# Four node-sum additions of a chunk placed behind the next chunk's first q-k product

## The edit

In the dot passes alone (`step_dot`) the additions of pairs 0 to 3 of a chunk no longer stand at the end of the step that weighs the chunk. They stand in the next step, behind the `multiply` of the first batch and ahead of `runs`. The node tiles' numbers, which were read into registers once for `fix` and the additions, are now read once for each. What is added, its order and its waits stay.

```diff
                 if chunk(f):
                     multiply(4 * f)
+                if chunk(d):
+                    tiles = e.node_tiles(nc, dve, 2 * d)
+                    dve.wait_ge(fixed, d + 1)
+                    for n in range(4):
+                        add(8 * d + n, tiles[n])
                 if chunk(c):
                     runs(c)
...
                 if chunk(c):
                     weigh(2 * c)
-                    tiles = e.node_tiles(nc, dve, 2 * c)
-                    fix(c, tiles[0])
+                    first_tile = e.node_tiles(nc, dve, 2 * c)[0]
+                    fix(c, first_tile)
                     weigh(2 * c + 1)
-                    dve.wait_ge(fixed, c + 1)
-                    for n in range(4):
-                        add(8 * c + n, tiles[n])
```

## The program it belongs to

```python
for l in range(2):
    xn = _layernorm(h, ln1_g[l], ln1_b[l])
    q = (xn @ wq[l] + bq[l]).reshape(n, 8, 32)       # k and v alike
    scores = jnp.einsum('ehd,ehd->eh', q[dst], k[src]) * scale
    m = jax.ops.segment_max(scores, dst, num_segments=n)
    ex = jnp.exp(scores - m[dst])
    z = jax.ops.segment_sum(ex, dst, num_segments=n)
    attn = ex / z[dst]
    agg = jax.ops.segment_sum(attn[:, :, None] * v[src], dst, num_segments=n)
    h = h + agg.reshape(n, 256) @ wo[l] + bo[l]
    ...                                              # norm and feed-forward
```

## The kernel as it stood

| | before |
|---|---|
| median of 3 runs | 5597.12 us (5595.05 to 5604.28) |
| the profiled execution's span | 5598.0 us |
| TensorE busy over the span | 3837.7 us (69%) |
| VectorE busy | 3567.2 us (64%) |
| ScalarE busy | 1691.0 us (30%) |
| GpSimd busy | 2922.7 us (52%) |

### One profiled run, no edit

One profiled execution on the slowest core, in us unless ns is written; L12 is line 12 of the kernel. 1 busy time (PEld: TensorE's weight loads), 2 busy tenths in 40 slices (PEclk: granted clock), 3 DMA queues, 4 the chain that ended last, 5 costly groups with the idle time before them and its releaser, 6 DMA issues. The chain is left out here.

```text
span 5598.0 us, 59687 instructions
## 1 busy us (share of the span) xinstructions
PE 3837.7 (69%) x16239; PEld 2931.1 (52%) x16239; DVE 3567.2 (64%) x6753; ACT 1691.0 (30%) x3460; POOL 2922.7 (52%) x2898
## 2 busy tenths in 40 slices
PE   1666577774887888656777758877777496955551
PEld 0565266662446677434555538655555384444441
DVE  8998655556775777667888862478888622132226
ACT  0001622222772222124555523345554232200000
POOL 3686677776776777304666600056666000077771
PEclk9756766666996777778999979989999798977775
DMA  1243244452113555426777730167777302333333
GB/s 46 55 99 69 44 134 133 130 120 49 18 9 106 137 136 136 84 81 189 203 200 201 193 85 16 64 202 200 199 200 190 84 1 75 145 107 106 105 104 45
DMA packets 280732, 629.94 MB, mean 113 GB/s; under 512 B 70604, under 2 KB 125232, under 8 KB 277296
## 3 DMA queue, kind: packets, MB, share of 16 engines
q0 software_dynamic: 159168, 436.21, 31.2%
q1 hardware_dynamic: 121328, 190.89, 10.6%
HBM read 560.35 MB, written 65.91 MB: 112 GB/s over the span
## 5 line engine op out<-in xcount | busy, mean ns | idle before, releaser
L1001 PE MATMUL edge_sums<-edge_rows,edge_hot 128*128 128x272 f32 (+2 forms) x3712 | 1277.6, 511 | 694.7 <-issue 254.0
L934 POOL DMA_INDIRECT edge_rows<-kv_rows,dst_index x928 | 878.3, 946 | 1160.4 <-POOLq L89 417.9
L1001 PEld LDWEIGHTS edge_sums<-edge_rows,edge_hot 128*128 128x128 f32 x3712 | 939.2, 261 | 964.2 <-issue 337.2
L934 POOL DMA_INDIRECT edge_rows<-rel_rows,dst_other_index x464 | 438.8, 946 | 694.8 <-ACTq L89 553.8
L934 POOL DMA_INDIRECT begun_rows<-xl_rows,dst_index x464 | 450.8, 971 | 193.2 <-issue 130.7
L934 POOL DMA_INDIRECT edge_rows<-rows,src_index x464 | 438.9, 946 | 164.1 <-issue 131.6
L203 POOL DMA_INDIRECT table_src<-src_src_stage_all x333 | 414.4, 1244 | 155.2 <-issue 100.1
L1270 PE MATMUL edge_own_rows<-dst_x,edge_hot_t 128*128 x1856 | 457.2, 391 | 37.7 <-ACT edge_hot_t L965 22.6
L1011 DVE TENSOR_TENSOR l_acc<-l_acc,edge_sums 128x258 f32 (+1 forms) x464 | 197.8, 426 | 396.5 <-PE edge_sums L1001 383.9
L1270 PEld LDWEIGHTS edge_own_rows<-dst_x,edge_hot_t 128*128 128x128 f32 x1856 | 351.2, 194 | 106.1 <-issue 53.5
L1011 DVE TENSOR_TENSOR last_acc<-last_acc,edge_sums 128x256 f32 x232 | 97.7, 421 | 429.8 <-PE edge_sums L1001 429.5
(11 more groups left out here) (436 smaller groups left out, 6552.0 us busy)
## 6 DMA issues: line engine op xcount, KB each, us to landing
edge_where<-local_dst SPq DMA_DIRECT2D x174, 256.0 KB, 3.5
dst_rank_keys<-in_dst SPq DMA_DIRECT2D x85, 312.5 KB, 3.4
rel_rows<-proj_out SPq DMA_DIRECT2D x25, 1024.0 KB, 3.8
edge_where<-local_src SPq DMA_DIRECT2D x58, 256.0 KB, 3.4
edge_rows<-kv_rows,dst_index POOLq DMA_INDIRECT x928, 3.8
kv_rows<-proj_out SPq DMA_DIRECT2D x50, 260.0 KB, 2.0
edge_rows<-rows,src_index POOLq DMA_INDIRECT x464, 2.8
begun_rows<-xl_rows,dst_index POOLq DMA_INDIRECT x464, 2.8
```

The source lines that it names most:

```text
L934: pool.indirect_dma_start(out=self.rows[:, h * U + b, 0:self.width], out_offset=None, in_=self.source[:, :], in_offset=bass.IndirectOffset ...
L1001: last = nc.tensor.matmul(sums[p % len(sums)][:, 0:width], self.hot[s % 2][:, 2 * (p % 4) + i, :], self.half(s)[:, 2 * (p % 4) + i, first: ...
```

## A guess before measuring

VectorE was taken to set the pace in the two dot passes, busy 122.24 of 140 us. Saving 58 x 0.52 = 30 us, with possibly more from the clock, it predicted 5563 us, range 5530 to 5590.

## Measured

The kernel needs nearly the same time, 0.14% less.

| | before | after |
|---|---|---|
| median of 20 runs each | 5596.38 us (5592.98 to 5604.28) | 5589.09 us (5584.65 to 5595.18) |
| the profiled execution's span | 5598.0 us | 5582.8 us |
| time ratio, 95% interval | | 0.9986 (0.9980 to 0.9993) |

The kernel became 7 us faster, 0.14%. That is real, but a quarter of the 30 us that the sum gave.

The account below looks back on a forecast made before the run.

Parts of the forecast that it names:

- the sum: In the two dot passes, 0.52 us saved in each of 58 chunks: 58 x 0.52 = 30 us.
- That the product would fit into the wait for the pair sums: The 1.22 us product runs from 2822.6 to 2823.8, inside VectorE's 2.2 us wait per chunk; the fourth addition still starts at 2825.98.
- That only about half of it is kept, since the second product then waits for the expansion: Second product starts at 2827.8 in place of 2828.33, after TensorE's expansion; about 0.5 of 1.2 us a chunk is kept.
- That the fourth pair isn't held up and that the second reading of the tile numbers costs nothing: First addition is stored by about 2824.3, before the fourth pair starts near 2824.9; the second reading hides under the product.
- That the saving can be multiplied by 58: Each of the 58 chunks in the dot passes saves the same 0.52 us, 30 us in all.
- a shorter chunk might spare some pairs the low stretch: Pairs start at the low clock; sparing some of them that stretch gains more, up to 1.2 us a chunk or 70 us.
- The way to a slower kernel: Low clock on the expansion before the second product: 1.89 us more, net 1.4 us a chunk, 5676 us; chance of slower 0.07.

## Looking back

### Why the prediction was wrong

The main cause: the half microsecond that the new order saves in a chunk was taken back by TensorE's clock, which in 27 of 50 chunks fell 1.0 to 2.1 us ahead of the pairs and stayed low about twice as long, so that the four pairs took 6.3 to 6.8 us instead of 5.4 to 5.6. The kernel went from 5596.38 to 5589.09 us, where 5563 was forecast. The forecast range ended at 5590, so the time lies just inside it. That is luck: no mechanism of the prediction leads there, and only a chance of 0.14 had been given to a change within 0.2%. The sum gave 30 us; the prediction shows no working for the other 4 us or so of its forecast.

- **That the product would fit into the wait for the pair sums** was right. VectorE's wait for them fell from 128.2 to 79.3 us over both passes, and the product starts as soon as VectorE has weighed the chunk's second half.
- **That only about half of it is kept, since the second product then waits for the expansion** was right. That wait is 0.50 us, and a chunk whose clock is as low as before (0.79 in the 8 us around the pairs' start) lasts 23.36 us, 0.53 us less than the 23.89 of such a chunk before; 0.52 was forecast.
- **That the fourth pair isn't held up and that the second reading of the tile numbers costs nothing** was right while the low clock lies on the pairs: they took 5.62 us in a short chunk, 5.60 before, and the first addition follows the product at once. With the pairs at the full clock the first half of it is false, as below.
- **That the saving can be multiplied by 58** was the step that failed. It took the pairs' 5.60 us as fixed, and so the time at which the fourth addition can start. The clock entered the forecast only as a gain: a shorter chunk might spare some pairs the low stretch. That came in two of 50 chunks (22.96 us), and the opposite in 27. Of the first 25 chunks of each pass, 23 are short (23.41 us in the mean) and 27 long (24.17 us), and in the long ones the granted clock around the start of the pairs is 0.57. The two kinds nearly cancel: the mean chunk went from 23.93 to 23.82 us, and 58 times 0.11 is 6 us.
- **The way to a slower kernel**, that the low clock comes to lie on the expansion the second product waits for, was the right thing to fear at the wrong place. The expansion took 1.89 us in short and long chunks alike; the low clock lay longer on the pairs, which run ahead of that expansion on TensorE and so delay it.

That the clock and not a new wait took the gain is shown by the chunks themselves: in a chunk of 23.36 us and in one of 24.25 us the second product waits alike for the expansion (0.50 and 0.49 us), while the pairs take 5.62 and 6.50 us. Holding the clock at full agrees. With 13 unused matmuls in TensorE's idle stretch ahead of the pairs the granted clock in the first pass is 1.00, the two kinds of chunk are gone, and the kernel before takes 5520.36 us and the changed one 5540.71 us. No gain of the new order is left, because there is no wait to fill: the pairs take 4.07 us in place of 5.60, and VectorE's wait for them in 570 us of the first pass falls from 47.5 to 5.3 us. A cost of it is left: the fourth pair waits 1.00 us for the first addition, which stands behind the product, and a chunk lasts 22.98 us in place of 22.55.

The idea that each chunk is simply held at 23.89 us by the clock didn't survive. An unused VectorE addition of a third of a microsecond in each chunk made the kernel before 25 us slower, more than its own 58 x 0.36 = 21 us, because 8 of 50 chunks got a longer low stretch; in the changed kernel it cost 6 us, as long chunks fell from 27 to 11 of 50. So which chunks meet the longer low stretch changes with the length of the chunk; why a given chunk meets it stays open, and these runs do not let one compute it ahead.

The Trainium skill, page "TensorE: Matmul & The Clock Gate", section "HAM oscillation — how this bites in real kernels", describes a loop whose idle wait before each burst of matmuls lets the clock fall, so that every burst starts at half speed. This trace agrees in the main: the pairs follow 3.99 us of idle TensorE, and the clock around their start is 0.79 or 0.57, against 1.00 where the idle stretch is filled. It differs in that not every burst starts slow: in a short chunk of the changed kernel the pairs started at the full clock, which fell 1.3 us behind their start.

The same page, section "Part 1: The HAM clock gate (the "warmup" mystery)", adds that the window of the activity monitor that sets the clock is free-running and isn't reset when a kernel starts. That would explain why chunks of one length meet the low stretch at different places; no run here isolates it.

### What to carry to other kernels

Before work is moved into a wait, ask why the wait is there: this one was there because matmuls behind an idle stretch ran for more than half of their time at the low clock (1.2 GHz), and filling the idle stretch with 13 unused matmuls was worth 76 us (5596 to 5520), where filling the wait with useful work was worth 7. A saving of half a microsecond in a loop whose matmuls start behind such an idle stretch can't be multiplied by the number of rounds without a look at the clock, since here the low stretch moved against the work; look at the granted clock of single rounds, not at its mean over a stage. And here moving an operation ahead of the one that frees a buffer cost nothing only as long as the buffer's producer was slow: with the clock at full the same order was 20 us slower.

### What was not expected of the hardware

- The granted clock around the pairs' start repeats in a pattern. In most of the changed kernel's second pass the chunks ran in threes, 23.36, 24.25 and 24.07 us, with 0.79, 0.57 and 0.57 in the 8 us around the start of the pairs, and their mean of 23.89 us is that of an ordinary chunk before the change.
- The 13 unused matmuls took 3.06 us of TensorE in each chunk and delayed nothing that mattered: in the chunk shown TensorE was done with them 0.90 us before VectorE released the pairs, and the kernel became 1.34% faster.
